# Language-model tower on one core: embedding product in rounded parts and rests, query bias on ScalarE

## The chip, the cores and the metric

The kernel runs on one NeuronCore of a Trainium2 chip. The metric is the device time of one execution in microseconds (us). Lower is better. The engines are TensorE (PE, with its weight loads shown as PEld), VectorE (DVE), ScalarE (ACT), GpSimd (POOL) and SyncE (SP, which here only starts DMAs). "h" is the hidden row of a token, "y" the output of the attention.

## What is computed

32 sequences of 128 tokens go through an adaptive embedding, one attention layer and one mixture-of-experts layer, all in float32:

```python
# embedding: four tables of widths 256, 64, 16, 4, each with a projection to 256
for i in range(4):
    e = take(embs[i], clip(ids - l_i, 0, r_i - l_i - 1))
    h += where((ids >= l_i) & (ids < r_i), e @ projs[i].T, 0)
# attention, 16 heads of 16, causal, with a linear position bias
k, q, v = split(layernorm(h) @ W_kqv + b_kqv)
attn = softmax(q @ k.T / 4 + slope * (j - i), masked where j > i)
h = h + (attn @ v) @ W_proj + b_proj
# experts: 32, top 8 of a softmax over the router's logits, capacity 256
x = layernorm(h)
h = h + sum over the chosen experts of w_e * (silu(x @ G_e) * (x @ U_e)) @ D_e
```

## The kernel before

The program has two stages. The first treats the 32 sequences in a software pipeline (`step` in each engine's block, run through `steps` or a loop of the engine). The second treats the 32 experts. The change lies in the first stage and in its setup.

In step i the engines work on several sequences at once: the gathers of the four embedding rows are for sequence i+3 (GpSimd, `gather`), the embedding product and the first layer norm for i+2, keys, queries and values for i+1, scores and softmax for i, the product with the values and the output projection for i-1, the second layer norm and the router for i-2, the choice of experts for i-3, and the counts for i-4. The order in which each engine issues the pieces is written out by hand in its `step`. Engines meet by semaphores (`wait`), which count sequences, or score groups (four a sequence).

The pieces around the change, in the order of one step:

- TensorE: `scores` (L1092), the fourth group of transposes of the last sequence's probabilities (L1111), transposes of the normalized h and of the gathered rows (`embedT`, L1161), `pv` (L1119), `hidden` (L1168, L1169), `keys` (L1137), `ytok` (transposes of the raw y, L1130), `values` (L1153), `queries` (L1137), transposes of the second norm's rows (L1079), groups 0 and 1 of the probabilities (L1111), transposes of y (L1079), group 2, `route` (L1188) and `output` (L1182).
- `hidden` multiplies the transposed embedding rows `embT` (340 wide: two pieces of 128 and one of 84) by the projection `projT`, three float32 products with 256 columns.
- ScalarE: copies of the probabilities' transposes (L551), of `embT` out of PSUM (L592, L593), of the transposed norm (L556) and of the raw y (L600), exponentials of group 0 (L544, four activations with a pointer bias), the copy of h (L606), exponentials of groups 1 and 2, the router's exponential (L572), and the copies of ln2T (L576) and of yT (L580), with group 3 at the end.
- VectorE: `scores` adds the position bias group by group (L737), `minima` gives each group's negated maximum (L743), which the exponentials take as bias. Behind them come the norm's statistics (L760, L763), `values` (L784), `divide` (L794), `keys` (L800, L802) and `queries` (L806), which adds the query bias, and then `norm1` (L772) and `residual` (L813).
- GpSimd: `step` raises the variance to -0.5 (L490) behind the four gathers (L467).

PSUM has eight banks. Keys and queries share bank 0 with score group 0; h shares bank 1 with score group 1 and with the transposes of group 1:

```python
        k_ps = bank[0][:, 0:KC * S].rearrange("p (c s) -> p c s", c=KC)
        q_ps = bank[0][:, KC * S:2 * KC * S].rearrange("p (c s) -> p c s", c=KC)
        probT_ps = [bank[2], bank[1], bank[6], bank[7]]
        h_ps = bank[1][:, 0:DM]
```

Of the kernel before, what the change touches and what calls it, by code (L numbers as in the profile page):

```python
# [5 lines left out]
def bass_lm_tower_kernel(  # L6
# [70 lines left out]
    with ctx:  # L77
# [31 lines left out]
        proj_rows = sb("proj_rows", [P, KC, EW])  # L109
        projT = sb("projT", [P, KC, DM])  # L110
        projT_r = sb("projT_r", [ER, DM])
        gate_rows = sb("gate_rows", [NE, DM])
# [15 lines left out]
        emb = sb("emb", [P, 2, EW])  # L128
        embT = sb("embT", [P, 2, (KC + 1) * P])
        h_all = sb("h_all", [P, NB, DM])  # L130
# [74 lines left out]
        k_ps = bank[0][:, 0:KC * S].rearrange("p (c s) -> p c s", c=KC)  # L205
        q_ps = bank[0][:, KC * S:2 * KC * S].rearrange("p (c s) -> p c s", c=KC)
        probT_ps = [bank[2], bank[1], bank[6], bank[7]]
# [37 lines left out]
        gathered = [sem(f"gathered{n}") for n in range(2)]  # L245
        embT_done = sem("embT_done")
        embT_copied = sem("embT_copied")
        h_done = sem("h_done")
# [8 lines left out]
        ln1T_copied = sem("ln1T_copied")  # L257
        qk_done = sem("qk_done")
        qk_ready = sem("qk_ready")
        v_done = sem("v_done")  # L260
# [172 lines left out]
        def _(pool):  # L433
# [28 lines left out]

            def gather(b, p):

                for n in range(4):
                    place = ids_all[:, b, n:n + 1] if known(b) and b < 2 else idx[:, p, n:n + 1]
                    nc.gpsimd.indirect_dma_start(  # L467
                        out=emb[:, p, STARTS[n]:STARTS[n] + WIDTHS[n]], out_offset=None, in_=EMBS[n],
                        in_offset=bass.IndirectOffsetOnAxis(ap=place, axis=0),
                        bounds_check=EMBS[n].shape[0] - 1, oob_is_err=False).then_inc(gathered[p], 16)  # L470

            def step(i, par, has, t):
# [12 lines left out]
                if has(3):  # L485
                    gather(i + 3, 1 - par)
                if has(2):
                    b, p = i + 2, par
                    wait(pool, var1_ready, b + 1)
                    nc.gpsimd.tensor_tensor(rs1[:, p, :], ve1[:, p, :], minus_half[:], ALU.pow).then_inc(rs1_ready, 1)  # L490

            pool.wait_ge(ids_ready, 1)
# [47 lines left out]
        def _(act):  # L540
# [37 lines left out]
            def yT_copy(b, p):  # L578
                wait(act, yT_done, b + 1)
                nc.scalar.copy(yT[:, p, :], yT_ps).then_inc(yT_copied, 1)  # L580

            def step(i, par, has):
                if has(-1):
# [3 lines left out]
                if first:  # L587
                    normal_copy(i + 1, 1 - par)
                if has(2):
                    b, p = i + 2, par  # L590
                    wait(act, embT_done, b + 1)
                    nc.scalar.copy(embT[:, p, 0:KC * P], embT_ps[:, 0:KC * P])  # L592
                    nc.scalar.copy(embT[0:ER, p, KC * P:], embT_ps[0:ER, KC * P:(KC + 1) * P]).then_inc(embT_copied, 1)  # L593
                if has(1) and not first:
# [12 lines left out]
                if has(0):  # L607
                    exps(i, par, 1)
                    exps(i, par, 2)
                if known(i) and i == NB - 1:  # L610
# [69 lines left out]
        def _(dve):  # L680
# [33 lines left out]
            dve.wait_ge(setup_T, 2)  # L714
            v.tensor_copy(projT[:], bank[0][:].rearrange("p (c n) -> p c n", c=KC))
            v.tensor_copy(projT_r[:], bank[1][0:ER, 0:DM]).then_inc(proj_ready, 1)
            v.tensor_copy(gateT[:], bank[2][:, 0:KC * NE].rearrange("p (c n) -> p c n", c=KC))
# [27 lines left out]
            def aggr2(b, p):  # L745
                v.bn_aggr(mv2[:, p, :], st2[:, p, :]).then_inc(mv2_done, 1)

            def eps2(b, p):
# [48 lines left out]
            def keys(b, p):  # L797
                wait(dve, qk_done, b + 1)
# [3 lines left out]
                v.scalar_tensor_tensor(kT[:, p, :, 1, :], k_ps, odd[:],  # L802
                                       kbias_odd[:].unsqueeze(2).to_broadcast([P, KC, S]), ALU.mult, ALU.add)

            def queries(b, p):
                v.tensor_tensor(qT[:, p, :, :], q_ps, qbias[:].unsqueeze(2).to_broadcast([P, KC, S]),  # L806
                                ALU.add).then_inc(qk_ready, 1)

# [49 lines left out]
            def step(i, par, has, t):  # L858
                same, other = par, 1 - par
                first = known(i) and i == -1  # L860
                if first:
                    values(i + 1, other)
                    keys(i + 1, other)
                    queries(i + 1, other)
                if has(-2):
# [9 lines left out]
                if has(-4) and not (known(i) and i == NB + 2):  # L875
                    count(i - 4, same, t(-4))
                if has(0):
                    minima(i, same, 0)
# [39 lines left out]
                if has(-3):  # L918
                    weight_sum(i - 3, other)
                if has(1) and not first:  # L920
                    queries(i + 1, other)
                if has(-3) and not (known(i) and i == NB + 2):
# [131 lines left out]
        def _(pe):  # L1054
# [27 lines left out]
            def scores(i, p):  # L1082

                wait(pe, qk_ready, i + 1)
                wait(pe, score_read, NC * i)
# [11 lines left out]
            def probT(i, p, c):  # L1097
# [4 lines left out]
                elif c == 1:  # L1102
                    wait(pe, h_copied, upto(i + 3))
                elif c == 2:
                    wait(pe, v_ready, upto(i + 2))
# [35 lines left out]
            def keys(b, p):  # L1141
                wait(pe, ln1T_copied, b + 1)
                wait(pe, score_read, NC * (b - 1) + 1)
                project_T(k_ps, wkqv, b, p)

            def queries(b, p):
                project_T(q_ps, wq, b, p).then_inc(qk_done, 1)

# [65 lines left out]
            def step(i, par, has, t):  # L1214
# [11 lines left out]
                if first:  # L1226
                    keep_busy(4)
                    keys(i + 1, other)
                    values(i + 1, other)
                    queries(i + 1, other)  # L1230
                if has(2):
# [13 lines left out]
                if has(-1):  # L1245
                    ytok(i - 1)
                if has(1) and not first:
                    values(i + 1, other)
                    queries(i + 1, other)
                if has(-2):  # L1250
# [146 lines left out]
```

## Time and profile before

| | |
|---|---|
| median of 3 runs | 635.01 us |
| lowest and highest | 633.94, 635.65 us |
| profiled execution | 632.18 us, of which the span of the engines is 630.4 |
| granted TensorE clock, mean | 0.981 of full speed |
| busy over the span | PE 574.6 (91%), PEld 502.8 (80%), DVE 487.1 (77%), ACT 411.1 (65%), POOL 377.1 (60%) |
| first stage, about | 15 to 396 us |
| experts, about | 396 to 630 us |

The profile shows one execution. The share of a whole span mixes the two stages, so the views by stretch and the timeline are of more use than these shares. A timeline row gives a start, a duration, the engine, the line, the operation and in brackets the idle time ahead of it with what ended it.
### The profile page before, as it was taken

The numbers are of one execution on the slowest core, as the hardware profiler recorded it, in microseconds if no ns is written. First come the engines' busy times: TensorE is split into PE (matmuls) and PEld (weight loads), VectorE is DVE, ScalarE is ACT, GpSimd is POOL, SyncE is SP. The second block draws the span as 40 slices with busy tenths as digits, with TensorE's granted clock in tenths as the row PEclk, the third lists the DMA queues.
The fourth block names the chain that finished last, engine by engine and source line by source line (L and its number), as shares of the span: only waits on it lengthen the run. The fifth ranks groups of instructions, "written<-read, shape, count | busy, mean of one in ns | idle before, by whom it ended". The sixth has DMA issues, their size and how long they took to land.

```text
span 630.4 us, 17029 instructions
## 1 busy us (share of the span) xinstructions
PE 574.6 (91%) x5164; PEld 502.8 (80%) x5164; DVE 487.1 (77%) x1688; ACT 411.1 (65%) x1185; POOL 377.1 (60%) x428
## 2 busy tenths in 40 slices
PE   5899999999999999999999986789999998998980
PEld 5888888888888888888878864679988887888870
DVE  6488999999899998999989996757776776766530
ACT  0188888878888788888878874156555555445440
POOL 7564655646566565655556211347777878778774
PEclk9999999999999999999999999599999999999996
DMA  4300011010100101001010011438887888877843
GB/s 110 112 3 19 21 30 30 19 37 19 37 19 19 37 19 37 19 19 37 19 37 21 21 37 38 133 92 183 179 189 176 177 170 181 178 179 158 175 71 42
DMA packets 54462, 48.84 MB, mean 77 GB/s; under 512 B 13847, under 2 KB 52122, under 8 KB 54428
## 3 DMA queue, kind: packets, MB, share of 16 engines
q0 software_dynamic: 16896, 18.07, 17.2%
q1 hardware_dynamic: 37532, 30.35, 16.2%
q8 instruction: 18, 0.29, 0.2%
q14 instruction: 16, 0.13, 0.1%
HBM read 35.60 MB, written 17.86 MB: 85 GB/s over the span
## 4 chain that ended last, share of the span: by engine, by line
PE 17%; POOL 16%; issue 11%; DMA 2%; ACT 2%; DVE 2%; POOLq 1%; SPq 0%; DVEq 0%; ACTq 0%
POOL out_dram L526 8%; POOL xg L516 6%; PE bank L1323 3%; DMA out_dram<-eo,rows_all 2%; PE bank L1111 1%; PE bank L1333 1%; ACT sc L544 1%; PE bank L1137 1%; PE bank L1182 1%; PE bank L1334 1%; POOL emb L467 1%; PE bank L1119 1%; PE bank L1092 1%; PE bank L1201 1%; PE bank L1061 1%
## 5 line engine op out<-in xcount | busy, mean ns | idle before, releaser
L544 ACT ACTIVATE sc<-sc,mn 128x128 f32<-128x128 f32 x512 | 160.0, 394 | 1.2 <-DVE mn L743 1.2
L467 POOL DMA_INDIRECT emb<-in_L_tok_emb_dram,idx x120 | 123.3, 1027 | 35.4 <-issue 33.7
L526 POOL DMA_INDIRECT out_dram<-eo,rows_all x64 | 103.0, 1609 | 31.3 <-DMA out_dram<-eo,rows_all 16.5
L551 ACT COPY pT<-bank 128x512 f32<-128x512 f32 x126 | 73.6, 585 | 31.4 <-PE bank L1111 29.6
L737 DVE TENSOR_TENSOR sc<-bank,bias_neg 128x512 f32<-128x512 f32 x128 | 83.6, 673 | 9.9 <-PE bank L1092 7.9
L476 POOL TENSOR_TENSOR rs<-ve,minus_half 128x1 f32<-128x1 f32 x32 | 17.5, 548 | 121.7 <-DVE ve L750 121.7
L516 POOL DMA_INDIRECT xg<-xrow,rows_all x64 | 63.4, 991 | 36.7 <-issue 18.6
L743 DVE TENSOR_REDUCE mn<-sc 128x4 f32<-128x512 f32 x128 | 83.1, 667 | 0.0
L1111 PE MATMUL bank<-ident,sc 128*128 128x128 f32 x512 | 73.3, 276 | 0.0
L653 ACT ACTIVATE eo<-bank,wcol 128x256 f32<-128x256 f32 x64 | 26.8, 471 | 66.0 <-DMA out_dram<-eo,rows_all 51.6
L1111 PEld LDWEIGHTS bank<-ident,sc 128*128 128x128 f32 x512 | 57.4, 141 | 10.7 <-issue 10.0
L1323 PE MATMUL bank<-xgT_hi,guT_hi 128*128 128x256 f32 x192 | 56.9, 297 | 1.5 <-DVE xgT_lo L1013 1.5
L1323 PE MATMUL bank<-xgT_hi,guT_lo 128*128 128x256 f32 x192 | 54.2, 282 | 0.0
L1323 PE MATMUL bank<-xgT_lo,guT_hi 128*128 128x256 f32 x192 | 54.2, 282 | 0.0
L1008 DVE TENSOR_TENSOR hT_a<-silu_a,bank 128x256 f32<-128x256 f32 x32 | 13.5, 421 | 50.0 <-ACT silu_b L646 28.7
L639 ACT CAST xgT_hi<-bank 128x512 fp32r<-128x512 f32 x32 | 18.7, 586 | 38.7 <-PE bank L1309 38.7
L1333 PE MATMUL bank<-dnT,hT_a 128*128 128x256 f32 x128 | 41.2, 403 | 2.0 <-DVE hT_b L1009 1.9
L1334 PE MATMUL bank<-dnT,hT_b 128*128 128x256 f32 x128 | 38.1, 379 | 0.0
L1323 PEld LDWEIGHTS bank<-xgT_hi,guT_hi 128*128 128x128 f32 x192 | 36.6, 191 | 1.7 <-issue 1.7
L1092 PE MATMUL bank<-kT,qT 32*128 32x256 f32 x512 | 36.7, 400 | 0.9 <-ACT h_all L606 0.6
L1168 PE MATMUL bank<-projT,embT 128*128 128x256 f32 x128 | 36.0, 403 | 0.9 <-ACT embT L593 0.6
L1323 PEld LDWEIGHTS bank<-xgT_hi,guT_lo 128*128 128x128 f32 x192 | 36.7, 191 | 0.0
(168 smaller groups left out, 1492.9 us busy)
## 6 DMA issues: line engine op xcount, KB each, us to landing
gu<-_L_ffn_gate_up_proj_dram SPq DMA_DIRECT2D x32, 256.0 KB
dn<-in_L_ffn_down_proj_dram SPq DMA_DIRECT2D x32, 192.0 KB, 3.8
xrow<-xr SPq DMA_DIRECT2D x32, 144.0 KB, 1.8
gu<-_L_ffn_gate_up_proj_dram SPq DMA_DIRECT2D x64, 64.0 KB
out_dram<-h SPq DMA_DIRECT2D x32, 128.0 KB, 1.8
emb<-in_L_tok_emb_dram,idx POOLq DMA_INDIRECT x120, 2.3
xg<-xrow,rows_all POOLq DMA_INDIRECT x64, 3.2
out_dram<-eo,rows_all POOLq DMA_INDIRECT x64
```

What stands on the lines that cost most here:

```text
L467: nc.gpsimd.indirect_dma_start(out=emb[:, p, STARTS[n]:STARTS[n] + WIDTHS[n]], out_offset=None, in_=EMBS[n], in_offset=bass.IndirectOffset ...
L516: nc.gpsimd.indirect_dma_start(out=xg[:, x, c, :], out_offset=None, in_=xrow, in_offset=bass.IndirectOffsetOnAxis(ap=rows_all[:, e, c:c + ...
L526: nc.gpsimd.indirect_dma_start(out=out, out_offset=bass.IndirectOffsetOnAxis(ap=rows_all[:, e, c:c + 1], axis=0), in_=eo[:, p, c, :], in_o ...
L544: last = nc.scalar.activation(sc[:, p, c, j, :], sc[:, p, c, j, :], ACT.Exp, bias=mn[:, p, c, j:j + 1], scale=-1.0)
L551: nc.scalar.copy(pT[:, c, :, :], probT_ps[c][:].rearrange("p (j s) -> p j s", j=HC)).then_inc(probT_copied, 1)
L737: v.tensor_tensor(sc[:, p, c, :, :], score_ps[c][:].rearrange("p (j s) -> p j s", j=HC), bias_neg[:, c, :, :], ALU.add).then_inc(score_rea ...
L743: v.tensor_reduce(mn[:, p, c, :], sc[:, p, c, :, :], axis=AX.X, op=ALU.min).then_inc(min_ready, 1)
L1092: last = mm(score_ps[c][:, r * 2 * S:(r + 1) * 2 * S], qT[rows, p, r, :], kT[rows, p, r, :, :].rearrange("p a s -> p (a s)"), start=True, ...
L1111: last = tr(probT_ps[c][:, j * S:(j + 1) * S], sc[:, p, c, j, :], ident[:])
L1323: last = mm(dst, w[:, p, k, m * P:(m + 1) * P], x[:, p, k, :], start=(n == 0), stop=(n == len(parts) - 1))
L1333: mm(o, hT_a[:, cs], dnT[:, p, 0, :], start=True, stop=False)
L1334: last = mm(o, hT_b[:, cs], dnT[:, p, 1, :], start=False, stop=True)
```

## The change

Four things are altered.

1. The projection is prepared in two parts, `projT_hi` (rounded to fp32r) and `projT_lo` (what the rounding left). ScalarE copies the transposed rows rounded (`embT_hi`), and VectorE subtracts to get the rest (`embT_lo`, `embed_rest`). `hidden` then makes nine fp32r products: hi with hi, hi with the projection's rest, and, behind a wait of their own, the rows' rest with hi.
2. TensorE issues `queries` ahead of `values`, into bank 1 and no longer bank 0, behind a wait for the copy of h and for score group 1.
3. ScalarE adds the query bias (`query_bias`, two activations) behind the third exponentials. VectorE's `queries` is gone, and `qk_ready` is split in `kT_ready` and `qT_ready`.
4. GpSimd raises the first variance ahead of the fourth gather.

```diff
-        projT = sb("projT", [P, KC, DM])
-        projT_r = sb("projT_r", [ER, DM])
+        projT_hi = sb("projT_hi", [P, KC + 1, DM], fp32r)
+        projT_lo = sb("projT_lo", [P, KC + 1, DM], fp32r)
...
-        q_ps = bank[0][:, KC * S:2 * KC * S].rearrange("p (c s) -> p c s", c=KC)
+        q_ps = bank[1][:, KC * S:2 * KC * S].rearrange("p (c s) -> p c s", c=KC)
...
                 if has(3):
-                    gather(i + 3, 1 - par)
+                    gather(i + 3, 1 - par, range(3))
                 if has(2):
                     b, p = i + 2, par
                     wait(pool, var1_ready, b + 1)
                     nc.gpsimd.tensor_tensor(rs1[:, p, :], ve1[:, p, :], minus_half[:], ALU.pow).then_inc(rs1_ready, 1)
+                if has(3):
+                    gather(i + 3, 1 - par, range(3, 4))
...
+            def query_bias(b, p):
+                wait(act, q_done, b + 1)
+                wait(act, score_done, NC * (b - 1))
+                for r in range(KC):
+                    last = nc.scalar.activation(qT[:, p, r, :], q_ps[:, r, :], ACT.Identity, bias=qbias[:, r:r + 1])
+                last.then_inc(qT_ready, 1)
...
-                    nc.scalar.copy(embT[:, p, 0:KC * P], embT_ps[:, 0:KC * P])
-                    nc.scalar.copy(embT[0:ER, p, KC * P:], embT_ps[0:ER, KC * P:(KC + 1) * P]).then_inc(embT_copied, 1)
+                    nc.scalar.copy(embT_hi[:, p, 0:KC, :], embT_ps[:, 0:KC * P].rearrange("p (c s) -> p c s", c=KC))
+                    nc.scalar.copy(embT_hi[0:ER, p, KC, :], embT_ps[0:ER, KC * P:(KC + 1) * P]).then_inc(embT_rounded, 1)
...
                     exps(i, par, 2)
+                if has(1) and not first:
+                    query_bias(i + 1, 1 - par)
...
-            v.tensor_copy(projT[:], bank[0][:].rearrange("p (c n) -> p c n", c=KC))
-            v.tensor_copy(projT_r[:], bank[1][0:ER, 0:DM]).then_inc(proj_ready, 1)
+            v.tensor_copy(projT_hi[:, 0:KC, :], bank[0][:].rearrange("p (c n) -> p c n", c=KC))
+            link(v.tensor_copy(projT_hi[0:ER, KC, :], bank[1][0:ER, 0:DM]))
+            v.tensor_tensor(projT_lo[:, 0:KC, :], bank[0][:].rearrange("p (c n) -> p c n", c=KC), projT_hi[:, 0:KC, :],
+                            ALU.subtract)
+            v.tensor_tensor(projT_lo[0:ER, KC, :], bank[1][0:ER, 0:DM], projT_hi[0:ER, KC, :], ALU.subtract
+                            ).then_inc(proj_ready, 1)
...
+            def embed_rest(b, p):
+                wait(dve, embT_rounded, b + 1)
+                v.tensor_tensor(embT_lo[:, p, 0:KC, :], embT_ps[:, 0:KC * P].rearrange("p (c s) -> p c s", c=KC),
+                                embT_hi[:, p, 0:KC, :], ALU.subtract)
+                v.tensor_tensor(embT_lo[0:ER, p, KC, :], embT_ps[0:ER, KC * P:(KC + 1) * P], embT_hi[0:ER, p, KC, :],
+                                ALU.subtract).then_inc(embT_copied, 1)
...
-            def queries(b, p):
-                v.tensor_tensor(qT[:, p, :, :], q_ps, qbias[:].unsqueeze(2).to_broadcast([P, KC, S]),
-                                ALU.add).then_inc(qk_ready, 1)
...
+                if has(2):
+                    embed_rest(i + 2, same)
                 if has(0):
                     minima(i, same, 0)
...
                 elif c == 1:
                     wait(pe, h_copied, upto(i + 3))
+                    wait(pe, qT_ready, upto(i + 2))
...
             def queries(b, p):
-                project_T(q_ps, wq, b, p).then_inc(qk_done, 1)
+                if known(b) and b == 0:
+                    pe.wait_ge(h_copied, 1)
+                else:
+                    wait(pe, h_copied, upto(b + 2))
+                wait(pe, score_read, NC * (b - 1) + 2)
+                project_T(q_ps, wq, b, p).then_inc(q_done, 1)
...
             def hidden(b, p):
+                wait(pe, embT_rounded, b + 1)
+                wait(pe, score_read, NC * (b - 2) + 2)
+                if known(b) and b == 1:
+                    pe.wait_ge(qT_ready, 1)
+                else:
+                    wait(pe, qT_ready, b - 1)
+                tiles = [(slice(0, P), c) for c in range(KC)] + [(slice(0, ER), KC)]
+                for n, w in enumerate((projT_hi, projT_lo)):
+                    for rows, c in tiles:
+                        mm(h_ps, embT_hi[rows, p, c, :], w[rows, c, :], start=(n == 0 and c == 0), stop=False)
                 wait(pe, embT_copied, b + 1)
-                wait(pe, score_read, NC * (b - 2) + 2)
-                for c in range(KC):
-                    mm(h_ps, embT[:, p, c * P:(c + 1) * P], projT[:, c, :], start=(c == 0), stop=False)
-                mm(h_ps, embT[0:ER, p, KC * P:(KC + 1) * P], projT_r[:], start=False, stop=True).then_inc(h_done, 1)
+                for rows, c in tiles:
+                    last = mm(h_ps, embT_lo[rows, p, c, :], projT_hi[rows, c, :], start=False, stop=(c == KC))
+                last.then_inc(h_done, 1)
...
                 if has(1) and not first:
+                    queries(i + 1, other)
                     values(i + 1, other)
-                    queries(i + 1, other)
```

The order on TensorE, in the loop over the sequences, from the raw y's transposes to the transposes of y. Before:

```order
255 L1130 MATMUL bank<-ident,y_raw 128x128 [waits ln1T_copied,y_raw_copied]
256 L1130 MATMUL bank<-ident,y_raw 128x128 x3
257 L1153 MATMUL bank<-wkqv,ln1T 128x256 [waits cnt_copied]
258 L1153 MATMUL bank<-wkqv,ln1T 128x256
259 L1137 MATMUL bank<-ln1T,wq 128x128 x4
260 L1079 MATMUL bank<-ident,xr 128x128 [waits embT_copied,ln2_ready]
263 L1111 MATMUL bank<-ident,sc 128x128 [waits score_read]
265 L1111 MATMUL bank<-ident,sc 128x128 [waits h_copied,prob_ready]
267 L1079 MATMUL bank<-ident,y 128x128 [waits y_ready]
```

The same place in the changed kernel:

```order
280 L1155 MATMUL bank<-ident,y_raw 128x128 [waits ln1T_copied,y_raw_copied]
282 L1162 MATMUL bank<-ln1T,wq 128x128 [waits score_read,h_copied]
283 L1162 MATMUL bank<-ln1T,wq 128x128 x3
284 L1183 MATMUL bank<-wkqv,ln1T 128x256 [waits cnt_copied]
285 L1183 MATMUL bank<-wkqv,ln1T 128x256
286 L1102 MATMUL bank<-ident,xr 128x128 [waits embT_copied,ln2_ready]
289 L1136 MATMUL bank<-ident,sc 128x128 [waits score_read]
291 L1136 MATMUL bank<-ident,sc 128x128 [waits qT_ready,h_copied,prob_ready]
293 L1102 MATMUL bank<-ident,y 128x128 [waits y_ready]
```

The queries (`wq`) moved ahead of the values, with two waits of their own, and group 1 of the probabilities' transposes now waits for `qT_ready`, ahead of the transposes of y.

The order on ScalarE, in the same loop, from the second exponentials to the copy of yT. Before:

```order
131 L544 ACTIVATE sc<-sc,mn 128x128 [waits min_ready]
134 L544 ACTIVATE sc<-sc,mn 128x128 [waits min_ready]
137 L572 ACTIVATE ex<-logits,nmax 128x32 [waits nmax_ready]
138 L576 COPY ln2T<-bank 128x256 [waits ln2T_done]
139 L551 COPY pT<-bank 128x512 [waits pv_done,probT_done]
140 L580 COPY yT<-bank 128x256 [waits yT_done]
```

In the changed kernel:

```order
145 L550 ACTIVATE sc<-sc,mn 128x128 [waits min_ready]
148 L550 ACTIVATE sc<-sc,mn 128x128 [waits min_ready]
150 L592 ACTIVATE qT<-bank,qbias 128x128 [waits score_done,q_done]
151 L592 ACTIVATE qT<-bank,qbias 128x128
153 L578 ACTIVATE ex<-logits,nmax 128x32 [waits nmax_ready]
154 L582 COPY ln2T<-bank 128x256 [waits ln2T_done]
155 L557 COPY pT<-bank 128x512 [waits pv_done,probT_done]
156 L586 COPY yT<-bank 128x256 [waits yT_done]
```

Two activations stand between the third exponentials and the copies that end in yT's.

The order on VectorE, in the same loop, from the first two bias additions to the third. Before:

```order
197 L737 TENSOR_TENSOR sc<-bank,bias_neg 128x512 [waits probT_done]
200 L737 TENSOR_TENSOR sc<-bank,bias_neg 128x512 [waits probT_done]
204 L756 TENSOR_SCALAR cnt<-bank 32x128 [waits cnt_out0]
206 L743 TENSOR_REDUCE mn<-sc 128x4 [waits score_read]
208 L737 TENSOR_TENSOR sc<-bank,bias_neg 128x512 [waits probT_done]
```

In the changed kernel:

```order
208 L757 TENSOR_TENSOR sc<-bank,bias_neg 128x512 [waits probT_done]
211 L757 TENSOR_TENSOR sc<-bank,bias_neg 128x512 [waits probT_done]
215 L783 TENSOR_SCALAR cnt<-bank 32x128 [waits cnt_out0]
217 L770 TENSOR_TENSOR embT_lo<-bank,embT_hi 128x256 [waits embT_rounded]
218 L772 TENSOR_TENSOR embT_lo<-bank,embT_hi 84x128
220 L763 TENSOR_REDUCE mn<-sc 128x4 [waits score_read]
222 L757 TENSOR_TENSOR sc<-bank,bias_neg 128x512 [waits probT_done]
```

The two subtractions stand ahead of the first minimum.

## Rows read from the trace of the kernel before

**Rows 1.** Busy time by engine, 50 to 370 us (count, clock, DMA share, GB/s)
```profile
core 0: us, PE busy (x) PEld busy (x) DVE busy (x) ACT busy (x) POOL busy (x), PEclk, DMA share, GB/s
50.00:370.00 320.00, 318.21 (x3238) 274.81 (x3237) 292.93 (x991) 268.37 (x801) 177.13 (x248) 1.00 0.09 26
```

**Rows 2.** Timeline of TensorE, one step (start, duration, engine, line, operation)
```profile
204.64 1.15 PE L1092 MATMUL bank<-kT,qT 32*128 32x256 f32 x16
...
208.15 1.13 PE L1168 MATMUL bank<-projT,embT 128*128 128x256 f32 x4
...
209.56 1.05 PE L1137 MATMUL bank<-ln1T,wkqv 128*128 128x128 f32 x8
...
210.88 1.03 PE L1153 MATMUL bank<-wkqv,ln1T 128*128 128x256 f32 x4
...
212.86 1.04 PE L1111 MATMUL bank<-ident,sc 128*128 128x128 f32 x8
213.73 0.38 PE L1079 MATMUL bank<-ident,y 128*128 128x128 f32 x2
...
214.75 1.11 PE L1182 MATMUL bank<-wproj,yT 128*128 128x256 f32 x4
215.79 1.15 PE L1092 MATMUL bank<-kT,qT 32*128 32x256 f32 x16
...
371.86 1.15 PE L1092 MATMUL bank<-kT,qT 32*128 32x256 f32 x16
```

**Rows 3.** Timeline of ScalarE, the same step
```profile
207.23 0.26 ACT L593 COPY embT<-bank 84x128 f32<-84x128 f32 x1
207.38 0.38 ACT L556 COPY ln1T<-bank 128x256 f32<-128x256 f32 x1
...
209.94 0.35 ACT L606 COPY h_all<-bank 128x256 f32 x1
210.21 2.45 ACT L544 ACTIVATE sc<-sc,mn 128x128 f32<-128x128 f32 x8
212.57 0.31 ACT L572 ACTIVATE ex<-logits,nmax 128x32 f32<-128x32 f32 x1
...
214.15 0.37 ACT L580 COPY yT<-bank 128x256 f32<-128x256 f32 x1
```

**Rows 4.** Timeline of VectorE, the same step and the next one's first bias addition
```profile
204.90 0.42 DVE L813 TENSOR_TENSOR h<-bank,hb 128x256 f32<-128x256 f32 x1
...
206.20 0.69 DVE L737 TENSOR_TENSOR sc<-bank,bias_neg 128x512 f32<-128x512 f32 x1 [0.36 <-PE bank L1092]
...
207.53 0.27 DVE L756 TENSOR_SCALAR cnt<-bank 32x128 bf16<-32x128 f32 x1
207.73 0.66 DVE L743 TENSOR_REDUCE mn<-sc 128x4 f32<-128x512 f32 x1
...
209.52 1.26 DVE L743 TENSOR_REDUCE mn<-sc 128x4 f32<-128x512 f32 x2
...
217.18 0.69 DVE L737 TENSOR_TENSOR sc<-bank,bias_neg 128x512 f32<-128x512 f32 x1 [0.28 <-PE bank L1092]
```

**Rows 5.** Timeline of TensorE in the expert stage, rounded products
```profile
431.19 0.36 PE L1323 MATMUL bank<-xgT_hi,guT_hi 128*128 128x256 f32 x1
431.39 0.28 PE L1323 MATMUL bank<-xgT_hi,guT_lo 128*128 128x256 f32 x1
...
433.31 0.28 PE L1323 MATMUL bank<-xgT_lo,guT_hi 128*128 128x256 f32 x1
```

**Rows 6.** Timeline of the start, VectorE, TensorE and ScalarE
```profile
16.52 0.48 DVE L730 MEMSET dnT<- 64x512 f32 x1
...
17.41 0.60 PE L1169 MATMUL bank<-projT_r,embT 84*128 84x256 f32 x2
...
27.90 0.37 ACT L606 COPY h_all<-bank 128x256 f32<-128x256 f32 x1 [1.66 <-PE bank L1169]
...
28.42 1.15 PE L1092 MATMUL bank<-kT,qT 32*128 32x256 f32 x16 [0.55 <-ACT h_all L606]
...
37.77 1.15 PE L1092 MATMUL bank<-kT,qT 32*128 32x256 f32 x16 [0.38 <-ACT pT L551]
```

More of the change, by code:

```diff
@@ L128, in bass_lm_tower_kernel @@
         emb = sb("emb", [P, 2, EW])
-        embT = sb("embT", [P, 2, (KC + 1) * P])
+        embT_hi = sb("embT_hi", [P, 2, KC + 1, P], fp32r)
+        embT_lo = sb("embT_lo", [P, 2, KC + 1, P], fp32r)
         h_all = sb("h_all", [P, NB, DM])
@@ L246, in bass_lm_tower_kernel @@
         embT_done = sem("embT_done")
+        embT_rounded = sem("embT_rounded")
         embT_copied = sem("embT_copied")
@@ L257, in bass_lm_tower_kernel @@
         ln1T_copied = sem("ln1T_copied")
-        qk_done = sem("qk_done")
-        qk_ready = sem("qk_ready")
+        k_done = sem("k_done")
+        q_done = sem("q_done")
+        kT_ready = sem("kT_ready")
+        qT_ready = sem("qT_ready")
         v_done = sem("v_done")
@@ L461, in prepare_gather, with gather @@
                 wait(pool, idx_copied, b - 1)
-            def gather(b, p):
-                for n in range(4):
+            def gather(b, p, tables):
+                for n in tables:
                     place = ids_all[:, b, n:n + 1] if known(b) and b < 2 else idx[:, p, n:n + 1]
@@ L609, in step @@
                     exps(i, par, 2)
+                if has(1) and not first:
+                    query_bias(i + 1, 1 - par)
                 if known(i) and i == NB - 1:
@@ L797, in keys @@
             def keys(b, p):
-                wait(dve, qk_done, b + 1)
+                wait(dve, k_done, b + 1)
                 wait(dve, score_done, NC * (b - 1))
@@ L802, in keys @@
                 v.scalar_tensor_tensor(kT[:, p, :, 1, :], k_ps, odd[:],
-                                       kbias_odd[:].unsqueeze(2).to_broadcast([P, KC, S]), ALU.mult, ALU.add)
-            def queries(b, p):
-                v.tensor_tensor(qT[:, p, :, :], q_ps, qbias[:].unsqueeze(2).to_broadcast([P, KC, S]),
-                                ALU.add).then_inc(qk_ready, 1)
+                                       kbias_odd[:].unsqueeze(2).to_broadcast([P, KC, S]), ALU.mult, ALU.add
+                                       ).then_inc(kT_ready, 1)
             def residual(b, p, t):
@@ L919, in step @@
                     weight_sum(i - 3, other)
-                if has(1) and not first:
-                    queries(i + 1, other)
                 if has(-3) and not (known(i) and i == NB + 2):
@@ L1082, in scores @@
             def scores(i, p):
-                wait(pe, qk_ready, i + 1)
+                wait(pe, kT_ready, i + 1)
+                wait(pe, qT_ready, i + 1)
                 wait(pe, score_read, NC * i)
@@ L1143, in keys @@
                 wait(pe, score_read, NC * (b - 1) + 1)
-                project_T(k_ps, wkqv, b, p)
+                project_T(k_ps, wkqv, b, p).then_inc(k_done, 1)
             def queries(b, p):
-                project_T(q_ps, wq, b, p).then_inc(qk_done, 1)
+                if known(b) and b == 0:
[4 more added lines that the diff above has]
+                project_T(q_ps, wq, b, p).then_inc(q_done, 1)
             def values(b, p):
@@ L1228, in step @@
                     keys(i + 1, other)
+                    queries(i + 1, other)
                     values(i + 1, other)
-                    queries(i + 1, other)
                 if has(2):
@@ L1247, in step @@
                 if has(1) and not first:
+                    queries(i + 1, other)
                     values(i + 1, other)
-                    queries(i + 1, other)
                 if has(-2):
```

## The prediction

> **What bounds the kernel now.** I read the share of the stages first. From 50 to 370 us the sequences run one behind another, and TensorE is busy 318.21 of 320 us there, at a granted clock of 1.00 [rows 1]. So until something else becomes longer, a step of this stage lasts as long as TensorE's work in it. The change touches nothing of the expert stage behind it (400 us on), so the whole question is the length of a step and of the start.
>
> Next the timeline of TensorE over one step [rows 2]. The score products start at 204.64 and the next ones at 215.79: a step is **11.15 us**. From the second sequence's scores at 37.77 [rows 6] to the last one's at 371.86 [rows 2] are 30 steps in 334.1 us, 11.14 each. The reader is to see that each row starts where the one before leaves off. The embedding product with the position at 208.15 (three fp32 products, six matmul instructions) holds TensorE until the keys' product at 209.56: 1.41 us.
>
> Then the timelines of ScalarE and VectorE over the same step [rows 3, 4], to find how much slack the others have. ScalarE's copy of the transposed y starts at 214.15, which is 0.04 behind the end of the transposes of y (213.73 + 0.38 = 214.11, [rows 2, 3]). So ScalarE waits there for TensorE, not the other way round. But earlier in the step it has no slack: its second group of exponentials starts at 210.21, just behind the copy of h (209.94) and also just behind the second minimum, which ends at 209.52 + 0.66 = 210.18 [rows 3, 4]. It then runs eight exponentials without a break until 212.57. That is the path to watch: VectorE's minima, ScalarE's exponentials, transposes, the copy of y, the output product, the next scores.
>
> **The change, part by part.**
>
> *Embedding product.* Six fp32 matmul instructions go, nine rounded ones come. The expert stage has rounded ones of the same shape, 128x256: the second starts at 431.39 and the eighteenth at 433.31, so 16 intervals of 0.12; the first one holds 0.20 [rows 5]. Nine cost 0.20 + 8 x 0.12 = 1.16 against 1.41. TensorE alone would need 11.15 - 0.25 = 10.90 a step. The bounds: 9 x 0.12 = 1.08, and 1.95 if each took the 0.216 of half an fp32 product (three products of two instructions in 1.41, less the pause of 0.1 at the start).
>
> *The rests on VectorE.* Two subtractions from PSUM, 128x256 and 84x128, stand ahead of the first minimum. The 128x256 addition of h from PSUM lasts 0.42, and the row of 0.27 at 207.53 is followed after 0.20, so 0.07 overlaps: 0.35. The smaller one I take at 0.19, near that 0.20. Together 0.54; bounds 0.45 and 0.62. Their wait (ScalarE's rounding, over at 207.23 + 0.26 = 207.49 [rows 3]) is met before VectorE arrives at 207.73 [rows 4]. Queued behind them are the minima, and ScalarE waits for those. The third fourth of the product (three matmuls with the rests) comes 0.8 into the product, at about 208.95, when the rests (done 208.35) are there.
>
> *Query bias.* VectorE loses one addition of 256 columns (about 0.33); its tail has an idle stretch anyway, so this gives nothing on the path. ScalarE gets two activations of 128 columns from PSUM with a pointer bias, behind its third exponentials. No such row exists. From above: exponentials of 128 columns with a pointer bias from SBUF, eight in 2.36, 0.295 each [rows 3]. From below: the plain 84x128 copy from PSUM, followed by the next row after 0.15 [rows 3]. Nearest is the exponential, with the same bias and columns; I take a little less for PSUM, 0.26 each: **0.52**, ends 0.30 and 0.59, plus 0.10 until the result is out. The Trainium skill (ScalarE: Activation LUTs, What ACT_TABLE_LOAD costs) states about 280 ns + 0.833 ns per column for an activation with a pointer bias and an overlap of about 93 ns for neighbours, so an estimate of 294 ns each, and 93 ns more for a pointer than for an immediate: a rule that speaks against cutting one VectorE addition into two such activations. By that rule, this part is 0.59 and the step 0.07 longer than below; the trace agrees with the rule for the exponentials (0.295 each).
>
> *The new wait.* The query product moves to bank 1, and the second group of transposes of probabilities writes bank 1 too. So TensorE now waits, ahead of that group, until ScalarE has added the query bias. Queued behind it are the transposes of y, the third group, the router and the output product, and through y's copy all of the next step.
>
> *Queries ahead of values, waiting for the copy of h.* The rests delay the first minimum's end from 208.39 to 208.93, so the first exponentials start 0.2 late and the copy of h ends near 210.49; TensorE comes to the queries at 210.88 - 0.25 = 210.63 [rows 2]. Cost 0 to 0.1, and covered by the wait above.
>
> *GpSimd.* The power of the variance goes ahead of the fourth gather. The first normalization no longer waits behind that gather; the gather itself is not needed before the transposes of the next step. Neither is on the path: 0 here.
>
> **The sum for a step.** From the scores on, with everything that is now in line:
> - scores to the first bias addition on VectorE: 206.20 - 204.64 = 1.56, in the next step 217.18 - 215.79 = 1.39; mean 1.47
> - from there to the second exponentials 210.21 - 206.20 = 4.01, plus the rests 0.54: 4.55
> - second and third exponentials: 2.36
> - query bias: 0.62
> - TensorE: start 0.15 behind a release (ScalarE's copy ends 27.90 + 0.37 = 28.27, scores start 28.42 [rows 6]); four of the eight transposes between 212.86 and 213.73, 0.44; y's two, 0.38: 0.97
> - ScalarE's copy of y: 0.04 + 0.37 = 0.41
> - start 0.15 and output product until the next scores, 215.79 - 214.75 = 1.04: 1.19
>
> That is **11.57**, over TensorE's own 10.90, so this path becomes the bound: 0.42 a step more than 11.15, and 30 steps give +12.6.
>
> **The start.** VectorE prepares the rounded projection and its rest, about 1.1 us more; its last setup fill ended at 16.52 + 0.48 = 17.00 [rows 6], now at 18.1. The first rests stand behind it and end near 18.7, the matmuls with them near 19.5, against an end of the first product at 17.41 + 0.60 = 18.01 [rows 6]: +1.5. The second product waits for rests behind the first keys: +0.2. In the first step, 9.35 long (28.42 to 37.77 [rows 6]), no transposes of y stand in between, the rests wait for the rounding (+0.85 with it) and the query bias and its wait come on top (+0.85): +1.7. Together **+3.4**, as an estimate from these rows; bounds 1 and 4.5.
>
> Sum: 12.6 + 3.4 = +16.0. The profiled execution took 632.18 (span 630.4), 2.8 below the median of 635.01; on it the forecast is 648.2, on the median **651.0 us**.
>
> With the low ends (rests 0.45, bias 0.30) a step is 11.26, so +3.3, and with a start of +2 640.3. With the high ends (rests 0.62, bias 0.59, both steps at 1.56, a start of 0.23 behind a release twice) it is 11.97, +24.6, near 663.
>
> **The rivals.**
> - *The path has slack that the rows hide* (for: ScalarE is busy only 268.37 and VectorE 292.93 of 320 us, [rows 1]; against: their idle time lies beside the path summed above, not on it). The step stays near 11.26: 638 to 645.
> - *Faster: TensorE stays the bound.* Place: the wait for the query bias ahead of the second group of transposes. TensorE would get there at about 212.8, 8.2 us into the step. If ScalarE has the bias out by then, the 0.25 is saved in all steps: -7.5, less what is left of the start's +3.4, about 631. It decides at a path of 10.90: the rests and the bias would have to cost 0.5 together, not 1.16. For it: TensorE's 318 of 320.
> - *Nothing measurable:* the start's +3.4 and a saving of 0.1 a step cancel: 633 to 637.
> - *More than forecast:* the costs at their high ends, or the rounded matmuls at 0.216 each, so that the change does not do what it says on TensorE: 11.15 + 0.54 = 11.69, near +19.6, 655; with the path's high ends 663.
>
> **Numbers.** Forecast (646 to 656): 0.60. Slack hidden (638 to 645): 0.16. More (656 to 664): 0.10. Nothing: 0.05. Faster: 0.09. The range 640 to 661 leaves out the last two, a part of the second and the top of the fourth. A measurement of this kernel tells 0.3% (1.9 us) from no change. Faster 0.09, same 0.05, slower 0.86.
>
> **What would show it.** Right: scores 11.5 to 11.7 apart; TensorE idle for 0.4 to 0.8 ahead of the second group of transposes, released by the query bias; the second exponentials waiting for a minimum in every step; the product at 1.16; the first scores near 30. Wrong: a TensorE still busy 318 of 320 and scores 10.9 apart (faster), or a wait of another kind in the step, such as the queries for the copy of h.

## The result and the profile after

The changed kernel takes 656.18 us (median of 5 runs, 654.65 to 657.43) against 634.85 for the one before: ratio **1.0346**, 95% interval 1.0314 to 1.0378. The forecast was 651.0 with a range of 640 to 661. The profiled execution took 654.65, its span is 652.9, 22.5 above the 630.4 of before.

The stretch of the sequences, in the changed kernel (columns as in [rows 1]):

```profile
50.00:390.00 340.00, 324.15 (x3370) 275.00 (x3368) 310.09 (x1029) 286.31 (x874) 180.22 (x250) 1.00 0.09 25
```

TensorE, 318 of 320 before, now idles in 5% of the time. The clock is the same. Where it idles, the timeline of TensorE shows over one step (for [rows 2]):

```profile
207.56 1.15 PE L1116 MATMUL bank<-kT,qT 32*128 32x256 f32 x16
...
211.07 0.62 PE L1204 MATMUL bank<-projT_hi,embT_hi 128*128 128x256 f32 x3
211.53 0.52 PE L1204 MATMUL bank<-projT_lo,embT_hi 128*128 128x256 f32 x3
211.88 0.52 PE L1207 MATMUL bank<-projT_hi,embT_lo 128*128 128x256 f32 x3
212.24 1.05 PE L1162 MATMUL bank<-ln1T,wkqv 128*128 128x128 f32 x8
...
215.54 0.60 PE L1136 MATMUL bank<-ident,sc 128*128 128x128 f32 x4
216.59 0.63 PE L1136 MATMUL bank<-ident,sc 128*128 128x128 f32 x4 [0.44 <-ACT qT L592]
217.05 0.38 PE L1102 MATMUL bank<-ident,y 128*128 128x128 f32 x2
217.27 0.60 PE L1136 MATMUL bank<-ident,sc 128*128 128x128 f32 x4
217.71 0.53 PE L1227 MATMUL bank<-gateT,ln2T 128*128 128x32 f32 x4
218.07 1.11 PE L1221 MATMUL bank<-wproj,yT 128*128 128x256 f32 x4
219.11 1.15 PE L1116 MATMUL bank<-kT,qT 32*128 32x256 f32 x16
```

The product is 212.24 - 211.07 = 1.17 (was 1.41). The third line of it, with the rests, starts without a wait. Then the second group of transposes starts 1.05 behind the first instead of 0.44, released by the query bias; from 80 to 390 us it waits for that bias in 26 steps, 12.5 in all. The step is 11.55 here; in the loop steps of 11.55 and of 11.74 take turns.

ScalarE over the same step (for [rows 3]):

```profile
212.89 0.35 ACT L620 COPY h_all<-bank 128x256 f32 x1
213.49 2.45 ACT L550 ACTIVATE sc<-sc,mn 128x128 f32<-128x128 f32 x8 [0.25 <-DVE mn L763]
215.84 0.60 ACT L592 ACTIVATE qT<-bank,qbias 128x128 f32<-128x128 f32 x2
216.34 0.31 ACT L578 ACTIVATE ex<-logits,nmax 128x32 f32<-128x32 f32 x1
...
217.47 0.37 ACT L586 COPY yT<-bank 128x256 f32<-128x256 f32 x1
```

VectorE (for [rows 4]):

```profile
208.94 0.69 DVE L757 TENSOR_TENSOR sc<-bank,bias_neg 128x512 f32<-128x512 f32 x1 [0.29 <-PE bank L1116]
...
210.47 0.40 DVE L770 TENSOR_TENSOR embT_lo<-bank,embT_hi 128x256 fp32r<-128x256 f32 x1
210.81 0.27 DVE L772 TENSOR_TENSOR embT_lo<-bank,embT_hi 84x128 fp32r<-84x128 f32 x1
211.00 0.66 DVE L763 TENSOR_REDUCE mn<-sc 128x4 f32<-128x512 f32 x1
...
212.79 1.26 DVE L763 TENSOR_REDUCE mn<-sc 128x4 f32<-128x512 f32 x2
...
220.68 0.69 DVE L757 TENSOR_TENSOR sc<-bank,bias_neg 128x512 f32<-128x512 f32 x1 [0.36 <-PE bank L1116]
```

The rests hold VectorE from 210.47 to 211.00, 0.53. The first bias addition starts 1.38 behind the scores in this step (208.94 - 207.56) and 1.57 in the next (220.68 - 219.11), and the next step is the longer one, 11.74. The second exponentials now wait for their minimum (0.25), and from then on ScalarE has no pause until the bias is out at 216.44.

Where the 22.5 came from, by the starts of the score products (all 32 groups of L1092 and L1116, of which the rows show some; the third ones start at 48.55 and 56.54, the last ones at 371.86 and 393.71):

| stretch | before | after | difference |
|---|---|---|---|
| to the first scores | 28.42 | 29.62 | +1.2 |
| first to second | 9.35 | 13.96 | +4.6 |
| second to third | 10.78 | 12.96 | +2.2 |
| third to last, 29 steps | 323.3 (11.15 each) | 337.2 (11.63 each) | +13.9 |
| last scores to the end | 258.5 | 259.2 | +0.6 |

The two long first steps, TensorE again (for [rows 6]):

```profile
29.62 1.15 PE L1116 MATMUL bank<-kT,qT 32*128 32x256 f32 x16 [0.55 <-ACT h_all L620]
31.56 0.44 PE L1102 MATMUL bank<-ident,ln 128*128 128x128 f32 x2 [0.80 <-DVE ln L799]
33.64 0.52 PE L1191 MATMUL bank<-ident,emb 128*128 128x128 f32 x2 [1.65 <-DMA emb<-in_L_tok_emb_dram,idx]
...
37.09 1.91 PE L1162 MATMUL bank<-ln1T,wkqv 128*128 128x128 f32 x8
38.79 1.91 PE L1162 MATMUL bank<-ln1T,wq 128*128 128x128 f32 x8
...
43.58 1.15 PE L1116 MATMUL bank<-kT,qT 32*128 32x256 f32 x16 [0.64 <-DVE kT L829]
...
46.89 0.44 PE L1191 MATMUL bank<-ident,emb 128*128 128x128 f32 x2 [1.36 <-DMA emb<-in_L_tok_emb_dram,idx]
...
56.54 1.15 PE L1116 MATMUL bank<-kT,qT 32*128 32x256 f32 x16
```

and GpSimd in the same place:

```profile
26.58 1.00 POOL L471 DMA_INDIRECT emb<-in_L_tok_emb_dram,idx  x1 [0.30 <-issue]
30.43 0.57 POOL L494 TENSOR_TENSOR rs<-ve,minus_half 128x1 f32<-128x1 f32 x1 [2.85 <-DVE ve L794]
31.18 1.04 POOL L471 DMA_INDIRECT emb<-in_L_tok_emb_dram,idx  x1 [0.18 <-issue]
```

GpSimd stands idle behind its third gather until the variance is there (2.85), and only then starts the fourth, at 31.18. TensorE waits for its rows from 31.99 to 33.64. In the second step the variance holds the fourth gather again, and the row at 46.89 shows a wait of 1.36. Behind the first of the two waits the clock had fallen. The stretch from 34 to 40 us in the changed kernel (busy columns as above, the clock is the third number from the end):

```profile
34.00:40.00 6.00, 5.38 (x25) 5.01 (x24) 4.11 (x9) 4.33 (x15) 2.59 (x3) 0.50 0.02 1
```

0.50 is 1.2 of 2.4 GHz, and the eight matmuls of the keys last 1.91 there and 1.05 at full clock. In the kernel before the clock was 1.00 in this stretch. Behind the second wait (1.36) it stayed at 1.00.

### The profile page after: what moved, and what is told of

Its sections match the earlier page's. It is cut to its first block, busy times and chain, and to the rows that moved or that the text cites. A ratio compares the mean times of both kernels' runs of the same rounds, so it can differ in the third digit from the quotient of the medians.

```text
span 652.9 us, 17434 instructions
## 1 busy us (share of the span) xinstructions
PE 577.4 (88%) x5260; PEld 500.7 (77%) x5260; DVE 500.9 (77%) x1722; ACT 425.6 (65%) x1249; POOL 375.4 (58%) x428
## 4 chain that ended last, share of the span: by engine, by line
POOL 17%; issue 13%; PE 9%; DMA 4%; ACT 4%; DVE 3%; POOLq 1%; SPq 0%; DVEq 0%; ACTq 0%
POOL out_dram L532 9%; POOL xg L522 7%; DMA out_dram<-eo,rows_all 3%; ACT sc L550 2%; PE bank L1362 1%; PE bank L1136 1%; PE bank L1221 1%; POOL emb L471 1%; PE bank L1116 1%; DVE sc L757 1%; DVE mn L763 1%; PE bank L1084 1%; PE bank L1372 1%; PE bank L1373 1%; PE bank L1227 1%
## 5 line engine op out<-in xcount | busy, mean ns | idle before, releaser
L1136 PE MATMUL bank<-ident,sc 128*128 128x128 f32 x512 | 78.9, 278 | 15.1 <-ACT qT L592 15.1
L480 POOL TENSOR_TENSOR rs<-ve,minus_half 128x1 f32<-128x1 f32 x32 | 18.0, 561 | 116.5 <-DVE ve L777 116.5
L669 ACT ACTIVATE eo<-bank,wcol 128x256 f32<-128x256 f32 x64 | 26.9, 471 | 67.9 <-DMA out_dram<-eo,rows_all 57.8
L494 POOL TENSOR_TENSOR rs<-ve,minus_half 128x1 f32<-128x1 f32 x32 | 18.8, 587 | 44.2 <-DVE ve L794 44.2
L1116 PE MATMUL bank<-kT,qT 32*128 32x256 f32 x512 | 36.7, 400 | 1.2 <-DVE kT L829 0.6
```

The lines of the kernel that those rows point to most:

```text
L1116: last = mm(score_ps[c][:, r * 2 * S:(r + 1) * 2 * S], qT[rows, p, r, :], kT[rows, p, r, :, :].rearrange("p a s -> p (a s)"), start=True, ...
L1136: last = tr(probT_ps[c][:, j * S:(j + 1) * S], sc[:, p, c, j, :], ident[:])
```

## The experiments

The first four (e1, e6, e2 and e3) take the change apart. e6 starts from the kernel before; all others start from the changed kernel, with each gather whole again as in e1. Each ratio is to the kernel before as it ran beside that experiment, on the same chip: 633.23 us for e1, e6, e2 and e3, 636.71 us for e7 to e10. So runs of the two sets are compared by their ratios. Steps are read from one profiled execution each, and in the stage of the sequences only: from the last scores to the end these executions take between 258.5 and 262.7, though no experiment changes the expert stage.

In every one of these kernels one step near the end of the stage is longer than its neighbours (12.13 in the kernel before, 12.54 in the changed one), and the very last is shorter. The totals over 29 steps hold them; the steps that are named are the usual ones.

**e1: gathers whole.** Only the order on GpSimd is undone.

```diff
-                    gather(i + 3, 1 - par, range(3))
+                    gather(i + 3, 1 - par, range(4))
...
-                if has(3):
-                    gather(i + 3, 1 - par, range(3, 4))
```

> The changed kernel, but all four gathers stand ahead of the power of the variance again, as before the change. Theory A (in the first two steps the fourth gather is held behind a wait for the variance, so its rows land late, TensorE waits for them and falls to half its clock): the stretch from the first to the third score products, 26.9 us in the changed kernel, falls to 21.5 to 23, the later steps stay near 11.6, and the kernel takes 650 to 652.5 (ratio 1.024 to 1.029 to before). Rival B (the start is long because of the rests on VectorE and the query bias alone): the stretch stays at 26 to 27 and the time at 656.

652.58 us, ratio 1.0293 (1.0259 to 1.0327). In the profile the first to the third scores take 22.3 (29.74 to 52.08) and not 26.9, and the steps behind are the same, 11.55 and 11.73. The clock stays at 1.00 from 34 to 40 us:

```profile
34.00:40.00 6.00, 4.58 (x36) 4.03 (x35) 5.21 (x13) 4.99 (x17) 3.55 (x6) 1.00 0.03 3
```

Theory A holds for the mechanism: in the profiles the split costs 4.6 in the first two steps (3.0 in the first, 13.96 against 10.96, and 1.6 in the second), and nothing in the steps behind. By the ratios it is 0.5%, 3.4 us, and the time came out a hair above the range that I had given (652.5, ratio 1.029).

**e6: the split alone,** added to the kernel before.

> The kernel before with the power of the variance ahead of the fourth gather as its one difference. Theory A: the steps stay 11.15, the first two steps get longer by 2 to 5 together (wait for the fourth gather's rows), 636.5 to 640. Rival B (the split costs only together with the late rests): 634 to 635.5, no difference.

639.32 us, ratio 1.0088 (1.0056 to 1.012). Steps of 11.15 as before, but the first two take 14.06 and 11.87 (before 9.35 and 10.78), 5.8 more. The time lies in the range of theory A; the two steps grew by more than the 2 to 5 I had given. TensorE in its first step:

```profile
32.14 0.44 PE L1163 MATMUL bank<-ident,emb 128*128 128x128 f32 x2 [1.65 <-DMA emb<-in_L_tok_emb_dram,idx]
...
36.13 1.92 PE L1139 MATMUL bank<-ln1T,wkqv 128*128 128x128 f32 x8
```

The same wait and the same slow products, without rests or query bias; the granted clock is 0.56 from 34 to 40 us. So the split does this by itself.

**e2: the rounded product and rests alone.** The query bias goes back to VectorE, queries behind values in bank 0, and VectorE's `keys` waits for both products again, as in the kernel before.

```diff
-                    query_bias(i + 1, 1 - par)
...
+            def queries(b, p):
+                v.tensor_tensor(qT[:, p, :, :], q_ps, qbias[:].unsqueeze(2).to_broadcast([P, KC, S]),
+                                ALU.add).then_inc(qT_ready, 1)
```

> The rounded product and its rests alone: VectorE adds the query bias as before the change, queries behind values and in bank 0, gathers whole. Theory A (the step of the changed kernel is a path over rests, exponentials, query bias, its wait and y's copy): without the bias and its wait the path is about 10.9, below or at TensorE's 10.9, so steps of 10.9 to 11.2 and, with a start about 2 longer, 630 to 639. Rival B (VectorE is now the bound by its own work, 0.54 more than before): steps of 11.3 to 11.7, 641 to 653. Rival C (the rounded product costs TensorE more than it saves): TensorE fully busy in steps above 11.2.

635.58 us, ratio 1.0028 (1.0006 to 1.005). The steps are 10.92 outside the loop, and 10.92 and 11.35 by turns in it. TensorE in one pair of steps:

```profile
205.27 1.15 PE L1111 MATMUL bank<-kT,qT 32*128 32x256 f32 x16
...
216.62 1.15 PE L1111 MATMUL bank<-kT,qT 32*128 32x256 f32 x16 [0.28 <-issue]
...
227.54 1.15 PE L1111 MATMUL bank<-kT,qT 32*128 32x256 f32 x16
```

and VectorE ahead of the late one:

```profile
215.86 0.41 DVE L822 TENSOR_TENSOR qT<-bank,qbias 128x256 f32<-128x256 f32 x1
```

It ends at 216.27, and the scores that need it start at 216.62. The profile names no releaser in this row; in six of the eleven such waits from 80 to 370 us it names qT. So theory A holds for most steps (TensorE's own 10.92, the 0.23 saved in full), and rival B, by its size, for nine of them, each 0.43 longer: VectorE, with the rests and still the query bias, is late with qT. Ahead of the late scores its first bias addition had started 1.59 behind the scores, ahead of the others 1.36; why that alternates, and whether it is what makes every other step late, I did not test.

The 29 steps behind the third scores take 322.3 in all, only 1.0 less than before, where 29 times 0.23 would be 6.7. The late steps take some 4 of the rest, the one long step near the end (13.05, before 12.13) another 1. The start until the third scores is 1.7 longer, and so the small saving is gone.

**e3: the query part alone,** with the fp32 product.

```diff
-                if has(2):
-                    embed_rest(i + 2, same)
...
+                for c in range(KC):
+                    mm(h_ps, embT[:, p, c * P:(c + 1) * P], projT[:, c, :], start=(c == 0), stop=False)
+                mm(h_ps, embT[0:ER, p, KC * P:(KC + 1) * P], projT_r[:], start=False, stop=True).then_inc(h_done, 1)
```

> The query part alone: ScalarE adds the bias behind its third exponentials, queries ahead of values in bank 1 with their waits, but the fp32 embedding product without rests, gathers whole. Theory A: path 11.57 - 0.54 = 11.0, below TensorE's 11.15, so steps stay at 11.15 to 11.25 and the kernel at 634 to 639. Rival B (the query bias and its wait are what costs, whatever stands ahead of it): steps of 11.5, 645 or more.

636.66 us, ratio 1.0054 (1.0026 to 1.0081). Steps of 11.18, at the last one 10.98 (before 10.14). Theory A holds: the bias and its wait fit below TensorE's 11.15 as long as no rests stand ahead. The changed kernel's last step, in which no rests are made either, is 10.99. So neither part alone costs more than 0.6%, and together (e1) they cost 2.9%: their delays lie one behind the other on one path, and only the sum exceeds the slack. (In e3 the bound is TensorE's 11.15, with the longer fp32 product.)

**e9 and e10: each part twice.** If both stand on the path, each addition must come out in full.

```diff
+                v.tensor_tensor(twice[:, p, 0:KC, :], embT_ps[:, 0:KC * P].rearrange("p (c s) -> p c s", c=KC),
+                                embT_hi[:, p, 0:KC, :], ALU.subtract)
+                v.tensor_tensor(twice[0:ER, p, KC, :], embT_ps[0:ER, KC * P:(KC + 1) * P], embT_hi[0:ER, p, KC, :],
+                                ALU.subtract)
```

> The changed kernel with whole gathers, and the two subtractions of the rests made twice a step (the added pair writes a spare tile, with no other effect). Theory A (the rests stand on the path that sets the step): 0.54 longer in each of 31 steps, steps of 12.15 to 12.2 and 667 to 671 against 652.6. Rival B (the rests are hidden and the bias and its wait alone make the step longer): steps stay at 11.64 and the time below 655.

669.76 us (1.0534, interval 1.0505 to 1.0563).

```diff
+                for r in range(KC):
+                    nc.scalar.activation(twice[:, p, r, :], q_ps[:, r, :], ACT.Identity, bias=qbias[:, r:r + 1])
```

> The changed kernel with whole gathers, and the two activations of the query bias made twice a step (the added pair writes a spare tile). Theory A (the bias stands on the path): 0.5 longer in each of 31 steps, steps of 12.1 to 12.15 and 666 to 670 against 652.6. Rival B (the bias fits in ScalarE's idle time and the rests alone make the step longer): steps stay at 11.64 and the time below 655.

669.79 us (1.0526, interval 1.0495 to 1.0557). TensorE's scores over two steps, with the rests twice:

```profile
211.92 1.15 PE L1119 MATMUL bank<-kT,qT 32*128 32x256 f32 x16
224.01 1.15 PE L1119 MATMUL bank<-kT,qT 32*128 32x256 f32 x16
236.25 1.15 PE L1119 MATMUL bank<-kT,qT 32*128 32x256 f32 x16
```

Most steps are 12.08 and 12.25 with the rests twice, and 12.06 and 12.24 with the bias twice, against 11.55 and 11.73: +0.53 and +0.51, the whole duration of what was added. Theory A holds for both.

**e7: queries in bank 3.** Nothing but score group 3 uses this bank, and it has been read by then. The wait of the transposes, that of the queries for the copy of h, and that of the embedding product for the query bias are no longer needed. In the rows of the changed kernel's step only the first of the three shows idle time.

```diff
-        q_ps = bank[1][:, KC * S:2 * KC * S].rearrange("p (c s) -> p c s", c=KC)
+        q_ps = bank[3][:, 0:KC * S].rearrange("p (c s) -> p c s", c=KC)
...
-                    wait(pe, qT_ready, upto(i + 2))
```

> Gathers whole, rounded product with its rests, query bias on ScalarE behind its third exponentials, but the query product in bank 3, so that no transposes of probabilities and no copy of h wait on it. Theory A (the step is VectorE's minima, the exponentials, and then ScalarE's own queue with the bias in it): the wait ahead of the second group of transposes goes, but y's copy still stands behind bias, router's exponential and two copies, so it starts only about 0.2 earlier: steps of 11.4 to 11.5, 645 to 649. Rival B (the wait of TensorE is what costs): steps of 11.0 to 11.2, 634 to 640.

642.15 us, ratio 1.0097 (1.0064 to 1.013); steps of 11.22 and 11.40. This is between the two theories: the three waits together were worth 0.33 a step, where I had said 0.1 to 0.2. The reason stands in TensorE's rows of the changed kernel. From 216.59 to the output product at 218.07 it runs four groups without a pause (transposes, y's, transposes, router), 1.48. The output product is behind TensorE's own queue there, not behind y's copy. Without the wait this queue starts earlier, and what is left is ScalarE's: in e7 it runs from the bias to y's copy without a pause, and TensorE comes to its output product late. The router's product, y's copy and the output product:

```profile
218.14 0.63 PE L1216 MATMUL bank<-gateT,ln2T 128*128 128x32 f32 x4
218.47 0.37 ACT L584 COPY yT<-bank 128x256 f32<-128x256 f32 x1
218.89 1.13 PE L1210 MATMUL bank<-wproj,yT 128*128 128x256 f32 x4
```

The output product starts 0.75 behind the router's, and 0.36 in the changed kernel (218.07 - 217.71).

**e8: the bias later as well,** behind y's copy and that of the second group of transposes.

```diff
                     exps(i, par, 2)
-                if has(1) and not first:
-                    query_bias(i + 1, 1 - par)
...
                     probT_copy(i, 1)
+                if has(1) and not first:
+                    query_bias(i + 1, 1 - par)
+                if has(0):
                     exps(i, par, 3)
```

> As the kernel with queries in bank 3, but ScalarE adds the query bias behind the copy of the second group of transposes, that is behind y's copy. Theory A (with the bias off the path to y's copy, what is left of the path is 10.7 to 10.9 and TensorE's 10.92 bounds): steps of 10.92 to 11.1, 627 to 633, faster than before. Rival B (the score products now wait for the late bias, or the fourth exponentials come too late): steps of 11.2 to 11.5, 636 to 648.

633.71 us against 636.71 of before on the same chip, ratio **0.9964** (0.9945 to 0.9983): 3.0 us faster than the kernel before, a small gain whose interval leaves out 1, and just above the 627 to 633 that I had given. ScalarE in one step:

```profile
214.23 0.37 ACT L584 COPY yT<-bank 128x256 f32<-128x256 f32 x1
214.49 0.58 ACT L555 COPY pT<-bank 128x512 f32<-128x512 f32 x1
214.97 0.63 ACT L590 ACTIVATE qT<-bank,qbias 128x128 f32<-128x128 f32 x2
```

and TensorE's scores around it:

```profile
204.86 1.15 PE L1115 MATMUL bank<-kT,qT 32*128 32x256 f32 x16
...
215.80 1.15 PE L1115 MATMUL bank<-kT,qT 32*128 32x256 f32 x16
```

The bias is out at 215.60, 0.2 ahead of the scores that need it; these are 10.94 apart, and the steps in the loop are 10.93 to 11.08, but for a long one of 12.70 near the end. TensorE is busy 317.25 of 320 us from 50 to 370 us, so it is the bound again, with its shorter product. The 29 steps behind the third scores take 3.8 less than in the kernel before, and the start until then is 2.4 longer (third scores at 50.98, not 48.55), so the whole gain is small.

## Why the prediction was right, and where it was not

**The bound before, and the path after: right but for one edge.** The scores are 11.63 apart on the mean, forecast 11.57. TensorE's wait ahead of the second group of transposes is 0.44 in the step shown (0.4 to 0.8 said), and from 80 to 390 us exponentials wait for a minimum 26 times, once a step. Item by item, over the step shown:

| item | forecast | measured |
|---|---|---|
| scores to first bias addition | 1.47 | 1.38 and 1.57 |
| to the second exponentials | 4.55 | 208.94 to 213.49: 4.55 |
| second and third exponentials | 2.36 | 2.35 |
| query bias until out | 0.62 | 0.60 |
| TensorE, y's copy, output, to the next scores | 0.97 + 0.41 + 1.19 = 2.57 | 216.44 to 219.11: 2.67 |

The last item was taken over y's copy. The path goes over TensorE's own queue behind the wait, which is 0.1 longer (e7). So this edge was the wrong one, of nearly the same length, and that the sum came out all the same is luck; the 0.10 is of the size of the 0.06 by which the mean step came out over the forecast (11.63 against 11.57).

**The prices: right.** The rests are 0.53 (forecast 0.54), shown by e9; the bias 0.50 to issue and 0.60 in all (0.52 and 0.62), shown by e10; the product 1.17 (1.16).

The rule of the Trainium skill (ScalarE: Activation LUTs, What ACT_TABLE_LOAD costs) gives an estimate of 0.59 to issue the two activations; here, with PSUM as the source, the measured one is 0.50, so the measurement decides, and it is less.

That the rests and the bias have to be added up, and that one of them alone nearly fits, e1, e2 and e3 show.

**GpSimd, "Neither is on the path: 0 here": wrong.** This step failed. It looked at the middle of the stage of the kernel before, where the variance is ready when the third gather is over:

```profile
212.54 1.00 POOL L467 DMA_INDIRECT emb<-in_L_tok_emb_dram,idx  x1 [0.30 <-issue]
213.31 0.15 DVE L767 TENSOR_SCALAR ve<-mv 128x1 f32<-128x1 f32 x1
```

In the first steps it is not, and a gather queued behind the wait for it comes late. (In the middle of the changed kernel GpSimd waits for the variance too, 0.71 in the step above, but TensorE does not wait for rows in that step.) This cost 4.6 with the change (e1) and 5.8 alone (e6). The start as a whole was mis-sized by it: forecast +3.4 and one step of +0.4, measured 1.2 + 4.6 + 2.2 = 8.0 until the third scores.

**The start without it: the size was about right.** In e1 the first scores come at 29.74, +1.3 (forecast 1.5 + 0.2), and the next two steps are 10.96 and 11.38, +1.6 and +0.6 (forecast +1.7 and +0.4).

**The sum.** 3.4 + 12.6 = 16.0 forecast; measured 22.5 in the profiles and 21.3 between the medians. The missing 6.5 are the split (8.0 until the third scores, against 3.5 in e1), some 1.7 in the 29 steps behind (0.06 each), and 0.6 behind the last scores. The median, 656.18, lies in the range of 640 to 661 but just above the band of 646 to 656 that had the chance of 0.60, and in the one called "more than forecast", though not for its reasons: the costs were not at their high ends, and the rounded matmuls not at 0.216.

**The rivals.** The faster one needed a path of 10.90 and did not come; e8 shows what it takes, which is the bias off the path. The hidden slack needed steps near 11.26; doubling either part lengthened the step by the whole of it (e9, e10), so there was none. "Nothing measurable" is ruled out by the interval. The one in which the rounded products cost 0.216 each did not come either: nine took 1.17.

## What to carry to other kernels

Before work is moved to an engine with idle time, look for the stretch in which that engine is on the path to the bound engine's next piece, and add up everything that the change puts into this stretch, on all engines: two parts that each fit in the slack can exceed it together. A wait that only guards a shared PSUM bank goes away when the product gets a bank of its own, if one is free at that time (e7), and work that is needed last should stand last in the queue (e8).

When an instruction that waits is moved ahead of a DMA's issue, check the first steps of the pipeline by themselves, where the producers are late, and not only the steady state.

## What the runs showed of the hardware

In the changed kernel TensorE waited 0.55, 0.80 and 1.65 us between 29 and 33.6 us. Its granted clock was 1.00 before, and then 0.50 (1.2 of 2.4 GHz) from 34 to 40 us; from 41 us on it was 1.00 again. The split alone (e6), with the same 1.65, shows 0.56 over those 6 us. In e1, with waits of 0.92, 0.62, 0.58 and 0.84 in the same stretch, the granted clock stayed at 1.00, and so it did in the changed kernel's second step behind a wait of 1.36. The first step became 3.0 longer than that of e1 in this way: the embedding product starts 1.9 later behind the scores; the product, the keys and the queries then hold TensorE for 2.1, 1.7 and 1.7 in place of 1.2, 0.9 and 1.0; and two later waits of e1 (0.58 and 0.84) are gone.
